# Opening reordered, norms spread over units, known waits filled with products of constants, router with gate weights stationary

## The edit

The first patch piece is loaded, rounded and split in two halves, and VectorE no longer waits for the parameters ahead of it; the orders of the opening on VectorE, ScalarE and TensorE change, and one weight split goes from GpSimd to VectorE. Twelve of the sixteen norms add the two halves of the features on VectorE ahead of the mean and of the variance, so that TensorE multiplies once instead of twice; their steps are laid at other places of the units, and the Newton step has three operations instead of four. TensorE computes products of a constant matrix, whose results are overwritten, at fixed places: 12 in the opening, and 23 in the last four units of each attention. The router takes the gate weights as the stationary side, so that its logits come out transposed, by chunk; they are turned for the search, and the gates need no turning.

```diff
--- before.py
+++ after.py
...
+LN_WHOLE = ((0, 0), (1, NC - 1), (2, 0), (3, NC - 1))
...
+        gateR = gateT[:, 0:2 * KD * GROWS].rearrange("p (a k e) -> p a k e", a=2, k=KD)
...
-        NSTART = FIRST_W + 1
+        NSTART = FIRST_W + 2
...
+                if i == 1:
+                    n = KF // 2
+                    sp.dma_start(x0_half(dst, 0).rearrange("p (k n) -> p k n", k=n), src[:, 0:n, :]).then_inc(x0_in, 16)
+                    dst, src = x0_half(dst, 1).rearrange("p (k n) -> p k n", k=n), src[:, n:KF, :]
...
-            def embed(c):
+            def embed(c, dc):
...
+                if dc == 0:
+                    pe.wait_ge(*((x0_low, 1) if c == 0 else piece_split(1 + c)))
+                if c >= 1:
+                    pe.wait_ge(h_set, KD * (c - 1) + dc + 1)
+                wl = [wslot[:, WSLOTS - 1, k, 0:KF * D].rearrange("p (a n) -> p a n", n=D) for k in range(2)]
+                split_products(pe, BD[dc][:, 0:w],
+                               lambda i: [t[:, i, dc * P:(dc + 1) * P] for t in wl],
+                               lambda i: [hid[:, c % 2, k, i * w:(i + 1) * w] for k in range(2)],
+                               KF, emb_mm,
+                               between=(lambda: pe.wait_ge(*piece_split(1))) if c == 0 and dc == 0 else None)
...
             def mean(n, c):
 
                 a, w = CHUNKS[c]
-                pe.wait_ge(NORMED[n], KD * (c + 1))
+                whole = (n, c) in LN_WHOLE
+                pe.wait_ge(*((NORMED[n], KD * (c + 1)) if whole else (ln_sum[n], halves(n, c))))
                 if before(n, c):
                     n0, c0 = before(n, c)
                     pe.wait_ge(ln_out[n0], c0 + 1)
+                if not whole:
+                    pe.matmul(BLN[:, 0:w], mean_w[:, :], sq[:, 0, 0:w], start=True,
+                              stop=True).then_inc(ln_mean[n], 1)
+                    return
...
             def variance(n, c):
                 a, w = CHUNKS[c]
-                pe.wait_ge(ln_sq[n], c + 1)
+                whole = (n, c) in LN_WHOLE
+                pe.wait_ge(*((ln_sq[n], c + 1) if whole else (ln_sum2[n], halves(n, c))))
+                if not whole:
+                    pe.matmul(BLN[:, 0:w], mean_w[:, :], sq[:, 0, 0:w], start=True,
+                              stop=True).then_inc(ln_var[n], 1)
+                    return
...
+                def keep_busy(kind, i, n):
+
+                    take_bank(kind, i)
+                    for _ in range(n):
+                        pe.matmul(job_bank(kind, i)[:, 0:P], mean_w[:, :], mean_w[:, :], start=True, stop=True)
...
                 for i in range(8):
+                    if l == 0 and i == QH:
+                        keep_busy("qk", i, 12)
...
                         project_v(u)
+                    if ln_due(l, u):
+                        mean(*ln_due(l, u))
+                    ahead = ("v", u + 1) if u + 1 < NUNIT else ("out", KD * (NC - 1))
+                    if u == NUNIT:
+                        keep_busy(*ahead, 6)
                     if 0 <= u - 1 < NUNIT:
                         transposes(2 * u - 1)
+                    if u == NUNIT + 1:
+                        keep_busy(*ahead, 5)
+                    elif u > 0 and due is None and not blocks:
+                        keep_busy(*ahead, 4)
...
                         variance(*ln_due(l, u - 1))
-                    if ln_due(l, u):
-                        mean(*ln_due(l, u))
 
             pe.wait_ge(*piece_split(0))
-            embed(0)
-            embed(1)
+            embed(0, 0)
+            embed(0, 1)
+            embed(1, 0)
             pe.wait_ge(consts, 1)
             mean(0, 0)
-            embed(2)
+            embed(1, 1)
             variance(0, 0)
-            embed(3)
+            for c in (2, 3):
+                for dc in range(KD):
+                    embed(c, dc)
             attention(0, 0)
...
-            def router():
-
-                pe.wait_ge(params, 5)
-                for g in range(NG):
-                    pe.wait_ge(ln_out[3], g // GC + 1)
-                    split_products(pe, BO[0][0:NTOK[g], g * E:(g + 1) * E],
-                                   lambda i: normed(i, cols(g)),
-                                   lambda i: [gateR[:, k, i * E:(i + 1) * E] for k in range(2)], KD,
-                                   log_mm)
+            def router(c):
+
+                a, w = CHUNKS[c]
+                if c == 0:
+                    pe.wait_ge(params, 6)
+                pe.wait_ge(ln_out[3], c + 1)
+                if c >= 2:
+                    pe.wait_ge(lt_out, c - 1)
+                split_products(pe, BO[c % 2][0:GROWS, 0:w],
+                               lambda i: [gateR[:, k, i, :] for k in range(2)],
+                               lambda i: normed(i, slice(a, a + w)), KD, lt_mm)
+
+            def turn_logits(c):
+
+                pe.wait_ge(lt_out, c + 1)
+                for g in GROUPS[c]:
+                    mm = pe.transpose(BT[0][0:NTOK[g], g * E:(g + 1) * E], logT[0:E, cols(g)], ident[0:E, 0:E])
+                mm.then_inc(log_mm, 1)
...
+                    if s in (2, 3, 5):
+                        router((2, 3, 5).index(s))
+                    if s in (5, 6, 7):
+                        turn_logits(s - 5)
+                    if s == KH:
+                        turn_logits(3)
...
-            def turn_gates(b):
-
-                if b >= 2:
-                    pe.wait_ge(gt_ready, b - 1)
-                for k, g in enumerate(GT_BATCH[b]):
-                    for row in (0, DH):
-                        mm = pe.matmul(BT[b % 2][row:row + E, k * GW:k * GW + TM],
-                                       gates[0:TM, g * E:(g + 1) * E], ident[0:TM, 0:TM],
-                                       start=True, stop=True, skip_group_check=True)
-                mm.then_inc(gt_mm, 1)
...
-            for i in range(FIRST_W):
-                high_part(i)
+            high_part(0)
+            act.wait_ge(x0_in, 16)
+            nc.scalar.activation(x0_half(piece_place(1)[0], 0), x0_half(piece_raw(1), 0), ACT.Copy).then_inc(x0_high, 1)
+            landed(act, 1)
+            nc.scalar.activation(x0_half(piece_place(1)[0], 1), x0_half(piece_raw(1), 1), ACT.Copy).then_inc(high_ready, 1)
+            high_part(2)
             nc.scalar.preload_act_table_set("natural_log_exp_and_others")
+            high_part(3)
...
-                    if ln_due(l, u - 1):
-                        square(*ln_due(l, u - 1))
...
+                    if ln_due(l, u):
+                        square(*ln_due(l, u))
...
             square(0, 0)
+            high_part(4)
+            inv_root(0, 0)
             high_part(FIRST_W)
-            inv_root(0, 0)
             high_part(FIRST_W + 1)
             high_part(FIRST_W + 2)
...
-            dve.wait_ge(small_in, 16)
...
+            def add_halves(n, c):
+
                 a, w = CHUNKS[c]
+                dve.wait_ge((h_set, h_attn[0], h_ff, h_attn[1])[n], KD * (c + 1))
+                n0, c0 = before(n, c)
+                dve.wait_ge(ln_var[n0], c0 + 1)
+                nc.vector.tensor_tensor(sq[:, 0, 0:w], h[:, 0, a:a + w], h[:, 1, a:a + w],
+                                        ALU.add).then_inc(ln_sum[n], 1)
+
+            def add_squares(n, c):
+                w = CHUNKS[c][1]
+                dve.wait_ge(ln_sq[n], c + 1)
+                nc.vector.tensor_tensor(sq[:, 0, 0:w], sq[:, 0, 0:w], sq[:, 1, 0:w],
+                                        ALU.add).then_inc(ln_sum2[n], 1)
+
+            def newton(n, c):
+                w = CHUNKS[c][1]
                 dve.wait_ge(ln_rs[n], c + 1)
                 r, t = rs[:, 0:w], rt[:, 0:w]
 
-                link(nc.vector.tensor_tensor(t, r, r, ALU.mult))
-                link(nc.vector.scalar_tensor_tensor(t, BLN[:, 0:w], EPS, t, ALU.add, ALU.mult))
-                link(nc.vector.tensor_scalar(t, t, -0.5, 1.5, ALU.mult, ALU.add))
-                link(nc.vector.tensor_tensor(r, t, r, ALU.mult))
+                link(nc.vector.scalar_tensor_tensor(t, BLN[:, 0:w], EPS, r, ALU.add, ALU.mult))
+                link(nc.vector.scalar_tensor_tensor(t, t, -0.5, r, ALU.mult, ALU.mult))
+                return tick(nc.vector.scalar_tensor_tensor(r, t, 1.5, r, ALU.add, ALU.mult))
+
+            def apply(n, c, root):
+
+                a, w = CHUNKS[c]
+                dve.wait_ge(dve_line, root)
...
+            def low_x0(k):
+                dve.wait_ge(*((high_ready, 2) if k else (x0_high, 1)))
+                high, low = piece_place(1)
+                nc.vector.tensor_tensor(x0_half(low, k), x0_half(piece_raw(1), k), x0_half(high.bitcast(F32), k),
+                                        ALU.subtract).then_inc(start_split if k else x0_low, 1)
+
             low_part(0)
-            low_part(1)
+            low_x0(0)
+            low_x0(1)
+            dve.wait_ge(small_in, 16)
...
+            low_part(2)
+            dve.wait_ge(mats_in, 64)
```

(184 more changed lines are left out.)

1 line of the change is left out of this document (removed).

## The program it belongs to

```python
h = tok(x)                                  # einsum over 768 pixels, + bias, + positions, class token
h = h + attn0(layernorm(h))                 # 16 heads of 64, causal
h = h + ffn0(layernorm(h))                  # 256 -> 1024 -> 256, quantised, piecewise-linear gelu
h = h + attn1(layernorm(h))                 # 16 heads of 64
y = layernorm(h)
logits = einsum('bld,ed->ble', y, gate_weight)
kth = sort(logits.reshape(-1))[4 * 256 * 6 - 1]
gates = logits * (logits >= kth)
h = h + sum_e gates[..., e] * (gelu(y @ w1[e].T + b1[e]) @ w2[e].T + b2[e])

layernorm(x) = (x - mean(x)) / sqrt(var(x) + 1e-5)
```

## The kernel as it stood

| | us |
|---|---|
| median of three runs | 1036.98 (1036.73 to 1046.01) |
| the profiled execution, time | 1043.69 |
| the profiled execution, span | 1041.9 |
| TensorE busy | 966.6 (93%) |
| VectorE busy | 572.0 (55%) |
| ScalarE busy | 543.1 (52%) |
| GpSimd busy | 158.4 (15%) |

### Profiler output for the unedited kernel

How to read it: one execution, slowest core, us unless ns; L and a number is a source line. 1 busy time by engine, 2 the same in 40 slices (tenths; PEclk the granted TensorE clock), 3 DMA queues, 4 the chain that set the end, 5 groups by cost and what they waited for, 6 DMA issues and landing times.

```text
span 1041.9 us, 18653 instructions
## 1 busy us (share of the span) xinstructions
PE 966.6 (93%) x7166; PEld 890.4 (85%) x7166; DVE 572.0 (55%) x1243; ACT 543.1 (52%) x1569; POOL 158.4 (15%) x174
## 2 busy tenths in 40 slices
PE   4699999998889989999998989999999999999998
PEld 4587878876868778879786989899999999999998
DVE  4736465555599664564636476754544444444442
ACT  3365454645366455454534553555555555556552
POOL 0152122211000022122211000052111111111111
PEclk9899999989699999999987699999999999999999
DMA  7230000001100200000001111111111111100001
GB/s 265 81 123 1 2 2 1 2 2 41 41 1 1 81 28 15 1 1 2 2 1 41 41 41 42 41 42 41 42 41 42 41 42 42 42 1 2 1 13 36
DMA packets 8637, 34.48 MB, mean 33 GB/s; under 512 B 610, under 2 KB 5090, under 8 KB 5220
## 3 DMA queue, kind: packets, MB, share of 16 engines
q1 hardware_dynamic: 8548, 33.28, 8.8%
HBM read 32.06 MB, written 1.22 MB: 32 GB/s over the span
## 4 chain that ended last, share of the span: by engine, by line
issue 30%; PE 23%; DVE 6%; POOL 5%; ACT 2%; POOLq 0%; DVEq 0%; ACTq 0%
PE D L531 8%; PE O L531 7%; POOL h L333 4%; PE O L655 2%; PE T L641 1%; PE S L630 1%; DVE wslot L1054 1%; DVE hid L1376 1%; PE S L531 1%; POOL h L345 1%; PE T L568 1%; DVE probsT L1156 1%; PE T L576 1%; PE S L624 1%; PE O L748 1%
## 5 line engine op out<-in xcount | busy, mean ns | idle before, releaser
L531 PE MATMUL O<-hid,wslot 128*128 128x300 f32 (+3 forms) x1680 | 245.5, 305 | 2.0 <-DVE hid L1165 2.0
L1376 DVE TENSOR_TENSOR hid<-work,hid 128x300 fp32r<-128x300 f32 (+1 forms) x256 | 137.1, 555 | 199.3 <-ACT hid L1011 197.1
L531 PE MATMUL D<-xn,wslot 128*128 128x300 f32 (+3 forms) x1368 | 230.5, 315 | 13.1 <-DVE h L1063 8.3
L531 PEld LDWEIGHTS O<-hid,wslot 128*128 128x128 f32 x1680 | 237.3, 192 | 3.3 <-DVE hid L1165 2.3
L531 PEld LDWEIGHTS D<-xn,wslot 128*128 128x128 f32 x1368 | 205.6, 196 | 18.5 <-issue 9.3
L1007 ACT ACTIVATE work<-D,prm 128x300 f32<-128x300 f32 (+1 forms) x128 | 66.7, 521 | 187.7 <-PE D L531 187.4
L906 ACT ACTIVATE probs<-S,negmax 111x111 f32<-111x111 f32 (+1 forms) x352 | 117.5, 359 | 79.6 <-DVE negmax L1141 79.2
L510 POOL TENSOR_TENSOR probs<-probs,rsum 111x444 f32<-111x444 f32 (+1 forms) x88 | 79.5, 904 | 413.2 <-DVE rsum L1149 413.2
L531 PE MATMUL S<-xn,wslot 128*128 128x300 f32 (+3 forms) x864 | 137.0, 307 | 0.0
L531 PEld LDWEIGHTS S<-xn,wslot 128*128 128x128 f32 x864 | 127.2, 194 | 0.3
L1141 DVE TENSOR_REDUCE negmax<-S 111x4 f32<-111x444 f32 (+1 forms) x88 | 52.5, 599 | 94.8 <-PE S L630 94.8
(11 more groups left out here) (152 smaller groups left out, 1178.5 us busy)
## 6 DMA issues: line engine op xcount, KB each, us to landing
raw<-in_moe SPq DMA_DIRECT2D x16, 1024.0 KB, 4.8
raw<-in_attn SPq DMA_DIRECT2D x8, 1024.0 KB, 4.9
work<-in_x SPq DMA_DIRECT2D x2, 1008.0 KB, 8.3
raw<-in_ffn SPq DMA_DIRECT2D x1, 1024.0 KB, 4.7
w2f<-in_ffn SPq DMA_DIRECT2D x1, 1024.0 KB, 8.3
raw<-in_x SPq DMA_DIRECT2D x1, 1008.0 KB, 6.8
out<-h SPq DMA_DIRECT2D x3, 300.0 KB, 2.9
raw<-in_w_lin SPq DMA_DIRECT2D x1, 768.0 KB, 4.2
```

The lines of the kernel that those rows point to most:

```text
L531: mm = pe.matmul(psum, a, b, start=(first and k == 0), stop=(k == 3 * n - 1))
L1376: nc.vector.tensor_tensor(moe_hid(s, 1), moe_g(s)[:, 0:w], moe_hid(s, 0).bitcast(F32), ALU.subtract).then_inc(m_hid, 1)
```

## A guess before measuring

TensorE was taken to bound the kernel almost throughout. Gains of 9 (opening), 7 (norms), 10 less 2 (fills), 5 (router) and 2 us (gates' turning) made 31 us in all: 1006 us, range 990 to 1024.

## Timing with the edit

Run time went down by 3.8%.

The changed kernel takes 1000.63 us (median of four runs, 1000.30 to 1002.64) against 1039.12 us (1036.73 to 1046.01): ratio 0.9623, 95% interval 0.9572 to 0.9674, so about 39 us less. The profiled execution took 1000.7 us, its span is 998.9 us; that of before had 1041.9 us, 43.0 more.

What follows compares the result with a forecast made beforehand.

Steps and rivals of the forecast that it cites:

- The opening: Start of the kernel: TensorE starts near 9.5 us instead of 13.03 and idles less before the first projection; counted 9 us.
- The norms' products: Twelve norms, two of them narrow, lose two fp32 matmuls each, at 0.32 us per matmul: 7 us gained.
- The fills at the attentions' ends: After each attention, some 15 us per layer kept at the higher clock save up to 7; counted 5 each, 10 in all.
- The fills in the opening: Not counted apart: all 58 fills are about 7 us by the 0.32 us, mostly in idle time, so minus 2.
- The router and the gates' turning: Router: 24 wide matmuls take 4 to 5 us instead of 7.5, 5 us gained; 22 short turning matmuls go, 2 us.
- The way to a slower kernel that was named: Attention: VectorE's additions delay moves, TensorE waits some 2 us in most of 44 units, clock falls: 1052 us; slower chance 0.04.

## Afterwards

### Why the prediction was right, and which of its terms were not

The forecast was 1006 us, in a range from 990 to 1024, and 1000.63 us came out. The direction and the places that were named (the opening, the norms, the ends of the attentions) hold; that the size came so near is in part luck, as one large gain had no term, two terms were too small, and one had the wrong sign. The measured gain of 39 us (1039.12 to 1000.63) has its main cause in the two attentions: the norms give about 22 us there, half by fewer products and half by the places of their steps, and the fills (the products of a constant matrix) at the attentions' ends give 14.

- **The opening** was counted at 9 us, because it takes VectorE's multiply out of the way of GpSimd's weight split and starts TensorE sooner. The opening alone, without its fills, made the kernel about 10 us faster (1034.85 against 1045.37 us, ratio 0.9904). The multiply went from 5.09 to 0.86 us. The Trainium skill, page "SBUF — State Buffer", section "SBUF: two separate sides", says that a VectorE operation with two SBUF inputs and a GpSimd operation that reads SBUF share a pair of ports, which one of them holds for its whole instruction. The trace agrees: GpSimd's subtraction ran from 36.56 to 41.08 us and the multiply, begun at 36.70, ended at 41.79.
- **The norms' products** were counted at 7 us. The step that failed is the reading of the row of 1.29 us with four records as four products; it is two, so a saved product is worth 0.64 us and not 0.32. With both halves multiplied again the kernel took 1011.85 us, 11.2 more.
- **The places of the norms' steps** had no term at all: the waits of TensorE for VectorE's copies, 12.6 us ahead of the transposes of the probabilities and 4.9 ahead of the products behind them, were taken as given. Changing the places in the kernel before, with the Newton step at three operations, made it about 11 us faster (ratio 0.9897): VectorE's block of seven norm steps no longer stood as a whole ahead of the copies, these waits fell from 17.5 to 9.6 us, and the clock stayed at 1.00 near 222 us, where it had been 0.60.
- **The fills at the attentions' ends** were counted at 10 us of gain: 15 us per layer at the lower clock, worth up to 7 and taken as 5. Taking them out cost 14.4 us (1015.02 us), about 7 per layer, which is that upper bound. Their cost was taken too low in length and too high in effect: by the same reading of records all 58 fills were put at 7 us, while the 12 of the opening alone took 2.84; yet those at the ends cost next to nothing, as the output projection started at the same time with and without them (238.48 and 238.43 us). The Trainium skill, page "TensorE: Matmul & The Clock Gate", section "HAM oscillation — how this bites in real kernels", says that waits between bursts of matmuls take the clock down, so that each next burst starts at half of it. The trace agrees on the next burst: the 24 products behind the waits took 5.43 us without the fills and 2.90 with them; but the waits, at most 1.8 us each, are shorter than those of that section's example.
- **The fills in the opening** were lumped with the others at 2 us of cost. They stand on the path: without them the kernel took 996.88 us, 3.7 less, of which the trace shows 2.6 at the first scores.
- **The router and the gates' turning** were counted at 5 and 2 us of gain. With the old ones put back the kernel took 997.94 us, so the new ones cost 2.7. The step that failed is that busy TensorE time was taken as time on the path: the old router's 7.5 us ran while the last norm was on its way through ScalarE and VectorE, and the new one waits 5.3 us in the same place. Nor was the clock 0.50 all through the old products: it was 1.00 at their start (584 to 588 us) and 0.50 only from 592 us on.

The parts, each measured singly, add up: 10 for the opening, 11 for the places, 11.2 for the products and 14.4 for the later fills, less 3.7 and 2.7, are 40 us, against 39 measured, or some 44 against the later runs of the kernel before. Its single runs spread from 1036 to 1048 us, with a mean clock between 0.977 and 0.964, and the changed kernel was not timed again beside the runs with parts taken out, so nothing finer than some 3 us is settled, nor how far the parts depend on each other. The way to a slower kernel that was named, VectorE's added operations delaying the moves, did not happen: the waits for its copies are 4.7 us where they were 17.5, and 12.2 without the later fills, which stand in them.

### What to carry to other kernels

Where an engine takes its work in order, ask of every long block on it which copy stands behind it: breaking up a norm's seven steps (about 11 us) was worth as much here as halving its products (11.2 us). Products of constants paid where another engine's chain set the next start and the work behind it was dense (14.4 us), and cost nearly their whole length where the next products were ready (2.6 of 2.84 us). Before taking work off the busiest engine, see what else was on its way meanwhile; work that fills a wait saves nothing when it goes, as with the router.

### What was not expected of the hardware

An fp32 product leaves two records: 12 calls in the opening gave 24 records of 2.84 us together, so a record's time is half a product's.

Without the later fills the clock fell to 0.50 at the end of the attention with no wait over 1.8 us there; TensorE had waited several times, for 0.5 to 1.8 us each, before it fell.

In the opening the clock is not the same in every run of the same work. The fills there ran at the higher level in the changed kernel, 2.84 us, and at the lower one, 4.47 us, both with the old router, whose opening is the same, and with both halves multiplied again:

```profile
42.60 4.47 PE L624 MATMUL D<-mean_w 128*128 128x128 f32 x24
```

Without them the clock stayed at 1.00 when they alone were taken out of the changed kernel, and fell (0.72 from 42 to 48 us) when the new opening alone was put into the kernel before. What decides it stays open.
